# Moving an expert subtile's down product one step later in TensorE's order

## The edit

`MD` of subtile j-2 with its `yo` and `xg` now stands in step j behind `GU` block 0; before, `MD` of j-1 stood at the end of step j, behind `GU` block 3. `HT` of j-1 moves from behind block 0 to behind block 1, just ahead of `XT` of j+1. The stage has one more step at its end (`moe_step(NJ + 1)`), and the last `MD` stays behind the first block of the last shared-expert part.

```diff
     if live:
         out += [("GU", j, 0)]
-    if j:
-        out += [("HT", j - 1)]
+    if j >= 2:
+        out += [("MD", j - 2), ("yo", j - 2)]
+        if j >= 4 and j - 4 + XG < NJ:
+            out += [("xg", j - 4 + XG)]
     split()
     if live:
         out += [("GU", j, 1)]
-        if j + 1 < NJ:
-            out += [("XT", j + 1)]
+    if 1 <= j <= NJ:
+        out += [("HT", j - 1)]
+    if j + 1 < NJ:
+        out += [("XT", j + 1)]
     split()
     if live:
         out += [("GU", j, 2), ("GU", j, 3), ("MS", j)]
-    if j:
-        out += [("MD", j - 1), ("yo", j - 1)]
-        if j >= 3 and j - 3 + XG < NJ:
-            out += [("xg", j - 3 + XG)]
     while splits:
         split()
     return out
@@
-    start, tail = moe_step(0), moe_step(NJ)
+    start = moe_step(0)
     seq += ends[:2] + start[:1] + ends[2:cut] + [("xti", BEFORE)] + start[1:] + ends[cut:]
     for j in range(1, NJ):
         seq += moe_step(j)
     after = [part for n in range(F_MOE, NF) for part in ffn_parts(n)]
-    seq += tail[:1] + after[0] + tail[1:]
+    seq += moe_step(NJ) + after[0] + moe_step(NJ + 1)
```

## The computation

```python
logits = x @ router_weight.T
top_v, top_i = jax.lax.top_k(jax.nn.softmax(logits), 2)
top_v = top_v / top_v.sum(axis=-1, keepdims=True)
for e in range(8):                              # I_MOE = 352, H = 512
    gu = x @ gate_up_proj[e].T
    gate, up = gu[:, :352], gu[:, 352:]
    cur = silu(gate) * up @ down_proj[e].T
    out = out + cur * combine[:, e:e + 1]
out = out + sigmoid(x @ shared_gate_w.T) * shared    # shared: silu-gated, 1408 wide
```

## Baseline

| | |
|---|---|
| time, median of 3 runs | 2022.51 us (2018.67 to 2027.03) |
| profiled execution | 2020.69 us, span 2018.9 us, granted clock 0.984 |
| PE, DVE, ACT, POOL busy | 94%, 59%, 47%, 21% |
| 1420 to 1500 us | PE busy 73.46 of 80.00 us, clock 0.96, DMA share 0.81 |
| 1500 to 1600 us | PE 99.08 of 100.00 us, clock 1.00, DMA share 0.91 |
| 1600 to 1700 us | PE 97.31 of 100.00 us, clock 1.00, DMA share 0.90 |
| 1700 to 1750 us | PE 47.28 of 50.00 us, clock 0.97, DMA share 0.87 |
| 1750 to 1780, 1780 to 1800 us | PE 30.00 of 30.00, 20.00 of 20.00 us, clock 1.00 |
| PE waits for moe_hidden, 1040 to 1800 us | 1.7 us in all, once |
| ACT waits for moe_dn_raw's DMA, 1420 to 1780 us | 49.3 us |
| ACT, mean of one | WG cast 782 ns, WD cast 619, HT 478, XT 588, silu 466, MD 688 |
| DVE, mean of one | WG 888 ns, WD 687, HT 550, XT 684, MS 519 |

### One profiled run, no edit

The page is one execution under the profiler, slowest core; times in us unless marked ns, Lnnn a source line. Parts: engine busy times, 40 slices in busy tenths (PEclk is TensorE's granted clock), DMA queues, the critical chain, the costliest instruction groups (busy, mean ns, idle before and its releaser), DMA issues.

```text
span 2018.9 us, 27889 instructions
## 1 busy us (share of the span) xinstructions
PE 1898.3 (94%) x9880; PEld 1536.5 (76%) x9880; DVE 1199.1 (59%) x2798; ACT 952.7 (47%) x1916; POOL 433.4 (21%) x438
## 2 busy tenths in 40 slices
PE   6779999999989999999999999999999999999996
PEld 5557777677767776777777777778889998999875
DVE  4556665564664574575575565664566666666575
ACT  4334444443443443444354344334566666666553
POOL 2301001001001001100100100120455555555222
PEclk9889999999999999999999999999999999999998
DMA  8976246346255337326536434555699898999596
GB/s 279 370 266 219 72 147 218 128 127 229 82 162 195 122 105 254 134 84 221 172 103 205 141 118 152 170 222 175 186 255 255 251 256 246 256 257 253 139 283 172
DMA packets 137705, 387.67 MB, mean 192 GB/s; under 512 B 16848, under 2 KB 16992, under 8 KB 130656
## 3 DMA queue, kind: packets, MB, share of 16 engines
q0 software_dynamic: 49584, 203.33, 33.7%
q1 hardware_dynamic: 87552, 182.49, 27.9%
q10 hardware_dynamic: 432, 0.07, 0.0%
HBM read 281.08 MB, written 104.74 MB: 191 GB/s over the span
## 4 chain that ended last, share of the span: by engine, by line
PE 77%; DVE 8%; DMA 8%; ACT 3%; issue 2%; SPq 1%; POOL 0%; DVEq 0%; ACTq 0%
PE banks L751 22%; PE banks L753 21%; PE banks L752 21%; PE banks L818 5%; DMA moe_dn_raw<-w_dn,w_index 3%; PE banks L832 2%; PE banks L838 2%; PE banks L825 1%; DMA xT_lo<-xt_scratch 1%; DMA ffn_w_raw<-w_ffn 1%; PE banks L939 1%; DMA out<-x 1%; PE banks L945 1%; PE banks L784 1%; DVE moe_gu_lo L1454 1%
## 5 line engine op out<-in xcount | busy, mean ns | idle before, releaser
L751 PE MATMUL banks<-xT_hi,ffn_gate_up_hi 128*128 128x512 f32 x704 | 299.2, 425 | 9.5 <-DMA xT_lo<-xt_scratch 5.8
L753 PE MATMUL banks<-xT_hi,ffn_gate_up_lo 128*128 128x512 f32 x704 | 277.9, 395 | 0.0
L752 PE MATMUL banks<-xT_lo,ffn_gate_up_hi 128*128 128x512 f32 x704 | 277.6, 394 | 0.0
L751 PE MATMUL banks<-moe_gu_hi,moe_xT_hi 128*128 128x352 f32 x568 | 197.6, 348 | 5.3 <-DVE moe_xT_lo L1461 5.3
L1017 ACT COPY q_one_head<-qT 32x128 f32<-32x128 f32 x512 | 151.1, 295 | 94.9 <-PE banks L818 89.7
L1454 DVE TENSOR_TENSOR moe_gu_lo<-moe_gu_raw,moe_gu_hi 128x704 fp32r<-128x704 f32 x156 | 136.0, 888 | 89.6 <-ACT moe_gu_hi L1074 88.6
L753 PE MATMUL banks<-moe_gu_hi,moe_xT_lo 128*128 128x352 f32 x568 | 184.0, 324 | 0.0
L752 PE MATMUL banks<-moe_gu_lo,moe_xT_hi 128*128 128x352 f32 x568 | 183.3, 323 | 0.0
L751 PEld LDWEIGHTS banks<-xT_hi,ffn_gate_up_hi 128*128 128x128 f32 x704 | 133.9, 190 | 52.9 <-issue 11.3
L752 PEld LDWEIGHTS banks<-xT_lo,ffn_gate_up_hi 128*128 128x128 f32 x704 | 134.4, 191 | 33.9 <-issue 9.1
L753 PEld LDWEIGHTS banks<-xT_hi,ffn_gate_up_lo 128*128 128x128 f32 x704 | 133.9, 190 | 29.2
(11 more groups left out here) (305 smaller groups left out, 4346.1 us busy)
## 6 DMA issues: line engine op xcount, KB each, us to landing
ffn_w_raw<-w_ffn SPq DMA_DIRECT2D x176, 384.0 KB, 3.2
att_w_hi<-att_w_split SPq DMA_DIRECT2D x112, 256.0 KB, 3.8
att_w_lo<-att_w_split SPq DMA_DIRECT2D x112, 256.0 KB, 4.5
x_normed_by_expert<-x_normed POOLq DMA_DIRECT2D x26, 771.0 KB, 17.0
x_in<-x SPq DMA_DIRECT2D x32, 256.0 KB, 4.4
x<-x SPq DMA_DIRECT2D x32, 256.0 KB, 5.6
out<-x POOLq DMA_DIRECT2D x32, 256.0 KB, 2.6
fin_ffn_out<-ffn_out SPq DMA_DIRECT2D x32, 256.0 KB, 7.1
```

The source lines that it names most:

```text
L751: pe.matmul(out_ap, l_hi, r_hi, start=start, stop=False)
L752: pe.matmul(out_ap, l_hi, r_lo, start=False, stop=False)
L753: return pe.matmul(out_ap, l_lo, r_hi, start=False, stop=stop)
```

## On the chip

Change in run time: -0.46%.

The changed kernel takes 2013.34 us (median of 8 runs, 2011.04 to 2014.60); the kernel before takes 2022.38 us beside it (8 runs, 2016.22 to 2028.09). The ratio is 0.9954, 95% interval 0.9942 to 0.9966: faster by 9 us. On another chip the same pair gave 2005.91 against 2020.20 us, ratio 0.9931 (0.9913 to 0.9949).

The account below looks back on a forecast made before the run. The prediction took TensorE to bound the expert stage, 95 to 100% busy between 1500 and 1800 us. Minus 7, plus 5, plus a few us meant no change within what is measured: 2024 us, range 2012 to 2042 us.

Parts of the forecast that it names:

- minus 7: Expert stage: TensorE's waits on moe_hT_lo (6.2 us) and moe_hidden (1.7 us) mostly go.
- plus 5: Next gate/up after the moved down product: TensorE waits 0.1 to 0.2 us in half the 71 steps, about 5 us.
- plus a few: Expert stage: late down weights now hold the transposes' eviction, costing a few us.
- The chain behind the down product: From moved down product's end to moe_xT_lo: 3.79 us less about 0.1, against TensorE's 3.57 us to the next gate/up.
- The strongest way to the slower side: Chain behind the down product 0.3 us late in each of 71 steps: 21 us, giving 2044 us.

## Looking back

### Why the prediction was wrong

The forecast was 2024 us, within half a per cent of before, from three terms: minus 7, plus 5, plus a few. The kernel took 2013.34 us against 2022.38. That is 0.46% less, so it lies inside the range and just inside the half per cent, but by the width of both: the forecast had no gain in it, and the cause of the gain was in none of its terms.

**The main cause.** The scatter-add that moved with the down product cleared GpSimd's row for the load of page 2's down weights. Before, the load stood behind an add that waited 9.31 us for other stores, TensorE then stood 4.73 us and worked at half clock afterwards, and one step (from one start of the x transposes to the next) took 13.51 us instead of 6.70. With that add alone moved behind the load, and nothing else, the kernel took 0.9962 and 0.9975 of before on two chips; with the load put back behind the add in the changed kernel, the ratio rose to 0.9990 (0.9977 to 1.0004), so that most of the gain was gone. In the trace this place is worth 6.8 of the 7.8 us by which the expert stage shortened.

**The second cause.** At the seven short pages, where a new page's down weights come late after a page of one subtile, ScalarE's first cast of them, which waits for the load, no longer holds up what TensorE needs next: 10.0 us above the usual step in those seven became 1.4 us, and they stayed at 0.8 us when the load was put back. Part of it is that ScalarE's stalls there are smaller (17.6 us in all before, 9.7 after), part that more of a stall is hidden (one of 2.2 us cost TensorE 0.89 us before and 0.30 after). With the old order of TensorE, ScalarE and VectorE and only the scatter-adds and x loads moved behind the weight loads, the seven steps fell to 1.6 us too, though the kernel got slower (1.0023); so which of the moved pieces earns the 8.6 us is argued from the traces, not shown. Nor is its net worth settled: in the first pair of traces 7.9 of the 8.6 us come back in other steps, and beside the kernel with the first add alone moved, the changed kernel was 9.5 us faster on one chip (2005.91 us against 2015.45).

**The step that failed: the sum looked at TensorE, ScalarE and VectorE alone.** It counted each piece's distance to its user but did not follow the scatter-add, which the diff moves too, through GpSimd's order. The longest wait on moe_xT_lo, 4.73 us, was in the rows and was left standing as if the change could not reach it. The chain of work before that wait has the DMA of page 2's down weights, 6.83 us from 1429.17 us, and GpSimd's timeline shows that it started so late because of the waiting add ahead of it. The missing term is 6.8 us, 2.1 of them for the clock.

**"The waits on moe_hT_lo and moe_hidden mostly go, minus 7."** Right in kind, too small. There were no waits on either in the changed kernel. The window read ended at 1800 us and missed two of seven waits on moe_hT_lo (8.1 us, not 6.2), and a wait of 1.81 us made a step 2.08 us longer; in step distances the seven were 10.0 us and fell by 8.6. The one wait on moe_hidden, 1.7 us, had 1.2 us at the lower clock behind it, so that its step fell by 2.8 us (9.60 to 6.77). Together that is 11.4 us where 7 were forecast. The reason given, that the hidden transposes start later while their result has as long as before, is right as far as it goes: they come 3 us later in the step, and the distance to the down product is the same. What it leaves out is ScalarE's late cast, behind which there now stands a down product's eviction that TensorE does not need soon.

**"0.1 to 0.2 us in half of the steps, about 5 us."** The mechanism held. 34 of 69 steps take between 6.74 and 6.85 us where 6.70 was usual; 34 times 0.06 is 2 us. The chain behind the down product was summed as 3.69 us; in the trace it is 3.55 us (from 1424.86 us, where the next block starts, to 1428.41), since back-to-back instructions overlap more than was allowed for, and TensorE needs 3.65 us instead of the 3.57 in the sum. So there is hardly a wait: TensorE loses some 0.08 us. The strongest way to the slower side, 0.3 us in every step, did not come.

**"Plus a few us for late down weights."** Held in kind, and larger: the other steps are 12.8 us above usual (10.4 on another chip) against 4.9 before. With the 2.8 us won at the wait on moe_hidden, 10.7 us came back, some 2 of them by the small loss above. ScalarE still waits 35.0 us for the down weights, and when a late piece falls ahead of the transposes of x, only 2.00 us of gate/up work cover it: eleven waits, 8.9 us.

With the missing 6.8 us, and 8.6 and 2.8 us in place of 7, the same sum gives 8.6 + 2.8 + 6.8 - 10.7 = 7.5 us, beside 7.8 us by which the stage shortened (0.2 us of the rest lie in its first step).

What stays open: why the second cause was worth under 2 us where the two kernels were measured apart and 9.5 side by side, which of the moved pieces earns it, and why the changed kernel with the load put back keeps only 0.1% in time (3.7 us by the medians) where its expert stage is 5.3 us shorter in the trace. One execution is traced per kernel; of the kernel with the load put back it was the fastest of twelve, 4.5 us below their median, and the executions of before differ among themselves by 12 us.

### What to carry to other kernels

- Where one list gives every engine its order, a move on TensorE's row moves the DMA that goes with it. Ask for each queue what stood behind the moved piece: an unrelated load behind a scatter-add that must wait for other stores started 7 us late here, and it was worth 6.8 us.
- For a late load look not only at how late it is but at what stands behind its first user on that engine. With the hidden transposes' eviction next in line, stalls of 2.24 and 3.15 us on ScalarE cost TensorE 0.89 and 1.81 us; with a down product's eviction next, stalls of 2.25 and 3.07 us cost 0.30 and 0.91.
- Starts of one instruction per step, subtracted, show in one row which steps are long, and add waits and clock together.

### What the runs showed of the hardware

TensorE's clock fell to 0.50 during the wait of 4.73 us and cost 2.1 us beyond it; with the 6.94 us wait it was 8.6 - 6.94 = 1.6 us. The length of a wait alone did not decide it: in the kernel before, the clock also fell after a wait of 1.66 us that ended at 1704.79 us (that step took 9.60 us, 1.2 us beyond the usual 6.70 and the wait), and it stayed at 1.00 after one of 1.81 us at 1493.49. With the first scatter-add alone moved, the clock fell after waits of 1.89 us (ended 1451.99) and 1.80 us (ended 1742.49), and those steps were 1.7 and 1.9 us beyond the usual and the wait. The Trainium skill, in "TensorE: Matmul & The Clock Gate", section "What's actually happening", says that the gate goes by how busy TensorE has been recently, and that its window runs free, without regard to when a kernel starts. By that rule two waits of like length may end differently, as these two did; no run here tests it.

The changed kernel's eight runs lie within 3.6 us, those of the kernel before within 12 us; on another chip it was six runs within 7.4 us and sixteen within 12.7.
